# A table of shifts gives each engine its own order of the first layer's items

## What was changed

Each engine asks `plan0` for its own order. Every item has a time, its slot plus 1/64 for each place in it; `MOVED` adds a shift in slots for a kind of item on an engine, and the list is sorted by that time. Three items become several: the pair and the gate fall into a g and an l half, the gate's clips and its silu are items of their own, and the q times k products of a window slot (qk) are parted from its evictions. Operations, operands, buffers and semaphores stay as they were. TensorE's turns at the shared bank still go by the order of `plan0("PE")`.

```diff
+MOVED = {'POOL': {('window', 11): 0.1, 'send': -3.6, ('tail', 2): 0.6}, 'DVE': {('tail', 1): 0.3, 'yev': 1.3, ('window', 14): -1.5, ('qk', 9): 1.5, ('window', 18): 0.1, ('qk', 6): 1}, 'PE': {('pair', 0): -0.3, 'down_e': 1.8, ('tail', 6): -2, ('tail', 5): -0.3}, 'ACT': {('tail', 6): -2, ('tail', 2): 0.6, ('tail', 5): -0.3, ('window', 3): 0.6}}
+
+def plan0(engine):
...
         for n in range(FRONT):
             slots[PERIOD * b + n].append(("window", b, n))
+            if n in CHUNK_AT:
+                slots[PERIOD * b + n].append(("qk", b, n))
...
         if k >= B:
             slots[at - 1].append(("sorted", k))
-        slots[at].append(("pair", k))
-        slots[at + 1].append(("gate", k))
+        slots[at] += [("pair", k, 0), ("pair", k, 1)]
+        slots[at + 1] += [("gate", k, 0), ("gate", k, 1), ("clip", k), ("silu", k)]
         slots[at + 2].append(("act", k))
         slots[at + 3].append(("down_e", k))
         slots[at + 4].append(("yev", k))
         at += (3,3,3)[k % 3]
-    for items in slots:
-        out += items
-    return out
+    moved = MOVED.get(engine, {})
+    timed = []
+    for n, items in enumerate(slots):
+        for i, item in enumerate(items):
+            kind = item[0::2] if item[0] in ("window", "qk", "tail", "pair", "gate") else item[0]
+            timed.append((n + i / 64 + moved.get(kind, 0), item))
+    return out + [item for _, item in sorted(timed, key=lambda t: t[0])]
...
-        first, second = plan0(), plan1()
+        first, second = plan0("PE"), plan1()
...
-            for what, *a in first:                      # each engine's loop, here TensorE's
+            for what, *a in plan0("PE"):
...
-            def pair_up(k):
+            def pair_up(k, pair):
...
-                for pair, (used, full) in enumerate((("gused", "gpair"), ("lused", "lpair"))):
-                    if k:
-                        pe.wait_ge(sem[used], k)
-                    for m in range(2):
-                        at = 128 * (2 * pair + m)
-                        ins = pe.matmul(PS[:, 2 * pair + m, :], w[:, at:at + 128], x, start=True, stop=True)
-                    signal(ins, full)
+                if k:
+                    pe.wait_ge(sem[("gused", "lused")[pair]], k)
+                for m in range(2):
+                    at = 128 * (2 * pair + m)
+                    ins = pe.matmul(PS[:, 2 * pair + m, :], w[:, at:at + 128], x, start=True, stop=True)
+                signal(ins, ("gpair", "lpair")[pair])
...
+            def products(b, n):                         # VectorE, taken out of window(b, n)
+                base = NCHUNK * b
+                if n == min(CHUNK_AT):
+                    dve.wait_ge(sem["qkv_sb"], 2 * b + 2)
+                for c in range(*CHUNK_AT[n]):
+                    r, w, m = CHUNKS[c]
+                    q, kk = (QKV[r][:, b % 2, j, :].rearrange("p (w q) -> p w q", q=WIN[r])[:, w:w + m] for j in range(2))
+                    full = [128, m, WIN[r], WIN[r]]
+                    if c >= 2:
+                        dve.wait_ge(sem["S"], base + c - 1)
+                    dst = G[:, c % 2, 0:m * WIN[r] ** 2].rearrange("p (w q k) -> p w q k", w=m, q=WIN[r])
+                    go("prod", dve.tensor_tensor(dst, bc(q, full, 3), bc(kk, full, 2), ALU.mult))
```

More of the change, by code:

```diff
@@ L55 @@
 BLOCKS_AT = 92
-def plan0():
+MOVED = {'POOL': {('window', 11): 0.1, 'send': -3.6, ('tail', 2): 0.6}, 'DVE': {('tail', 1): 0.3, 'yev': 1.3, ('window', 14): -1.5, ('qk', 9): 1.5, ('window', 18): 0.1, ('qk', 6): 1}, 'PE': {('pair', 0): -0.3, 'down_e': 1.8, ('tail', 6): -2, ('tail', 5): -0.3}, 'ACT': {('tail', 6): -2, ('tail', 2): 0.6, ('tail', 5): -0.3, ('window', 3): 0.6}}
+def plan0(engine):
     out = []
@@ L481, in split @@
                     load(STAGE[:, 1], A["w3"][e + 1], "staged")
-            for what, *a in first:
-                if what == "pair":
-                    passing(*a)
+            for what, *a in plan0("SP"):
+                if (what, *a[1:]) == ("pair", 0):
+                    passing(a[0])
                 elif what == "yev" and a[0] >= B:
@@ L661, in tail @@
                     signal(ins, "aux_full")
-            def pair_up(k):
+            def pair_up(k, pair):
                 w, x = (WS0, XNT[:, k]) if k < B else (WB[:, (k - B) % 4], XST[:, k % 2])
-                if k >= B:
+                if k >= B and pair == 0:
                     j = k - B
@@ L922, in tail, with gate, silu @@
                        bias=FB1[:, c:c + 1])
-            def gate(k):
+            def gate(k, s):
                 bias = WS0[:, 512:516] if k < B else WB[:, (k - B) % 4, 512:516]
[L926 to L930, removed]
+                act.wait_ge(sem[("gpair", "lpair")[s]], k + 1)
+                if k:
+                    act.wait_ge(sem[("gused", "lused")[s]], k)
+                go(("h3g", "h3l")[s], H3[:, s, :], PS[:, 2 * s + 1, :], ACT.Identity, bias=bias[:, 2 * s + 1:2 * s + 2])
+            def silu(k):
                 act.wait_ge(sem["gg"], k + 1)
@@ L940, in split @@
                 go("split_hi", SPH[:], STAGE[:], ACT.Copy)
-            for what, *a in first:
+            for what, *a in plan0("ACT"):
                 if what == "norm":
@@ L963, in _ @@
                     gate(*a)
+                elif what == "silu":
+                    silu(*a)
                 elif what == "split":
@@ L1115, in window @@
                     go("wpv1", ins)
-            for what, *a in first:
+            for what, *a in plan0("POOL"):
                 if what == "stats":
@@ L1345, in window_out @@
                 go(f"wout{r}", dve.tensor_tensor(WO[r][:], WO[r][:], WM[r][:], ALU.mult))
+            def products(b, n):
[10 more added lines that the diff above has]
+                    go("prod", dve.tensor_tensor(dst, bc(q, full, 3), bc(kk, full, 2), ALU.mult))
             def window(b, n):
                 base = NCHUNK * b
[L1349 to L1352, removed]
+                if n - 2 in CHUNK_AT:
+                    for c in range(*CHUNK_AT[n - 2]):
                         r, w, m = CHUNKS[c]
@@ L1363, in window @@
                         dve.wait_ge(sem["S_sb"], base + c + 1)
[L1364 to L1371, removed]
                 if n == 10:
@@ L1406, in tail, with gate, clip @@
                     dve.sem_inc(sem["s_done"], 1)
-            def gate(k):
+            def gate(k, s):
                 bias = WS0[:, 512:516] if k < B else WB[:, (k - B) % 4, 512:516]
[L1410 to L1416, removed]
+                dve.wait_ge(sem[("gpair", "lpair")[s]], k + 1)
+                dve.wait_ge(sem[("h3g", "h3l")[s]], k + 1)
+                if k >= 2:
+                    dve.wait_ge(sem["a"], k - 1)
+                go(("gused", "lused")[s], dve.scalar_tensor_tensor(UL[:, k % 2, s, :], PS[:, 2 * s, :],
+                                                                   bias[:, 2 * s:2 * s + 1], H3[:, s, :],
+                                                                   ALU.add, ALU.mult))
+            def clip(k):
                 dve.wait_ge(sem["gused"], k + 1)
@@ L1461, in _ @@
             init(dve.memset(ONES[:], 1.0))
-            for what, *a in first:
+            for what, *a in plan0("DVE"):
                 if what == "stats":
@@ L1493, in _ @@
                     window(*a)
+                elif what == "qk":
+                    products(*a)
                 elif what == "tail":
@@ L1497, in _ @@
                     gate(*a)
+                elif what == "clip":
+                    clip(*a)
                 elif what == "act":
```

## What the kernel has to compute

```python
# windowed attention, two branches of 32 channels, 8 heads of 4; windows of 10 and 20, shifted by 5 and 10
xi = rmsnorm(x @ down_w + down_b, norm1_w)
q, k, v = xw @ qkv_w + qkv_b            # per window
attn = softmax(einsum('bnqhd,bnkhd->bnhqk', q * scale, k) + bias + amask)
out  = einsum('bnhqk,bnkhd->bnqhd', attn, v) @ pw + pb
x = x + concat(o1, o2) @ up_w + up_b
h = rmsnorm(x, norm2_w)
s = x + gelu(h @ ffn_w1 + ffn_b1) @ ffn_w2 + ffn_b2
# experts: a shared one, and the best 2 of 8 for each token
h1, h3 = x @ w1 + b1, x @ w3 + b3       # 128 -> 256
u = h1 * h3
g, l = minimum(u[::2], 7), clip(u[1::2], -7, 7)
y = (g * sigmoid(1.702 * g) * (l + 1)) @ w2 + b2
```

## Baseline

| what | value |
|---|---|
| time, median of 3 | 1690.67 us (1688.75 to 1697.45) |
| profiled execution, its time | 1694.64 us |
| its span | 1692.8 us |
| busy TensorE / VectorE / ScalarE / GpSimd | 1126.0 / 1084.2 / 681.9 / 502.4 us |
| mean granted clock of TensorE | 0.76 |

### Profiler output for the unedited kernel

One profiled execution on the slowest core, in us unless ns is written; L12 is line 12 of the kernel. 1 busy time (PEld: TensorE's weight loads), 2 busy tenths in 40 slices (PEclk: granted clock), 3 DMA queues, 4 the chain that ended last, 5 costly groups with the idle time before them and its releaser, 6 DMA issues.

```text
span 1692.8 us, 16891 instructions
## 1 busy us (share of the span) xinstructions
PE 1126.0 (67%) x5366; PEld 607.9 (36%) x5366; DVE 1084.2 (64%) x1815; ACT 681.9 (40%) x1166; POOL 502.4 (30%) x513
## 2 busy tenths in 40 slices
PE   4455554655655666224366587899998778787885
PEld 4322233333433334102222232588862323232221
DVE  4378857776766663327677675566666868787861
ACT  1023143343343343022133456344446665667663
POOL 2308862232232230323543157200011302213110
PEclk9986766777777777655556777899987777888885
DMA  8301221212212121142303034565523334363400
GB/s 270 125 7 62 68 63 63 70 44 69 70 44 70 58 62 41 32 60 35 60 26 53 14 71 117 133 204 193 198 88 63 51 45 57 44 85 42 71 21 6
DMA packets 73866, 125.08 MB, mean 74 GB/s; under 512 B 13553, under 2 KB 31154, under 8 KB 73778
## 3 DMA queue, kind: packets, MB, share of 16 engines
q1 hardware_dynamic: 65586, 107.22, 25.7%
q0 software_dynamic: 8192, 16.79, 3.9%
HBM read 57.81 MB, written 40.37 MB: 58 GB/s over the span
## 4 chain that ended last, share of the span: by engine, by line
PE 41%; DVE 18%; POOL 13%; ACT 10%; issue 9%; DMA 3%; SPq 2%; DVEq 0%; ACTq 0%; POOLq 0%
PE PS L674 6%; PE PS L816 6%; PE PS L773 6%; PE PS L793 4%; POOL XS1D L1185 4%; POOL XS0D L1140 4%; PE PS L835 4%; PE PS L625 3%; ACT P L883 3%; PE PS L753 2%; POOL YG L1169 2%; DVE MX L1577 2%; PE PS L692 2%; PE PS L739 2%; DMA KS<-MAG 2%
## 5 line engine op out<-in xcount | busy, mean ns | idle before, releaser
L1577 DVE TENSOR_REDUCE MX<-PS 128x1 f32<-128x512 f32 x512 | 323.9, 685 | 134.5 <-PE PS L753 126.8
L883 ACT ACTIVATE P<-PS 128x512 f32<-128x512 f32 x512 | 278.0, 596 | 196.0 <-PE PS L793 193.9
L793 PE MATMUL PS<-QS,KS 50*128 50x512 f32 x512 | 140.9, 547 | 106.2 <-ACT P L883 100.5
L753 PE MATMUL PS<-KS,QS 48*128 48x512 f32 x512 | 151.4, 589 | 58.1 <-DVE MX L1577 31.9
L773 PE MATMUL PS<-P,V 128*32 128x512 f32 x1024 | 185.7, 808 | 0.0
L625 PE MATMUL PS<-G,HEADSUM 128*128 128x400 f32 (+2 forms) x160 | 93.0, 720 | 93.4 <-DVE WS L1362 93.3
L1169 POOL DMA_INDIRECT A<-Y1D,POS x64 | 73.4, 1147 | 270.8 <-DMA Y1D<-YE 179.3
L753 PEld LDWEIGHTS PS<-KS,QS 48*128 48x128 f32 x512 | 59.0, 228 | 214.8 <-DVE MX L1577 105.4
L793 PEld LDWEIGHTS PS<-QS,KS 50*128 50x128 f32 x512 | 61.3, 236 | 168.1 <-ACT P L883 144.4
L1371 DVE TENSOR_TENSOR G<-QKV 128x400 f32<-128x400 f32 (+1 forms) x80 | 58.5, 749 | 73.7 <-PE PS L625 73.2
L816 PE MATMUL PS<-XRH,WH 128*128 128x512 f32 (+1 forms) x276 | 104.2, 419 | 0.0
(11 more groups left out here) (211 smaller groups left out, 2112.4 us busy)
## 6 DMA issues: line engine op xcount, KB each, us to landing
WH<-W1SD SPq DMA_DIRECT2D x23, 704.0 KB, 4.4
QS<-EH SPq DMA_DIRECT2D x64, 128.0 KB, 4.3
KS<-EH SPq DMA_DIRECT2D x64, 128.0 KB, 6.2
WB<-in_wb SPq DMA_DIRECT2D x23, 322.0 KB, 2.7
XS<-XS0D SPq DMA_DIRECT2D x23, 256.0 KB, 2.7
Y0D<-YE SPq DMA_DIRECT2D x23, 256.0 KB, 2.0
XS<-XS1D SPq DMA_DIRECT2D x23, 256.0 KB, 3.7
Y1D<-YE SPq DMA_DIRECT2D x23, 256.0 KB, 2.7
```

The lines of the kernel that those rows point to most:

```text
L753: signal(pe.matmul(PS[:, s % 4, :], QS[rows, u % 3, hp, 128 * t:128 * t + 128], KS[rows, u % 3, hp, :], start=True, stop=True), "ms")
L793: signal(pe.matmul(PS[:, 4 + s % 2, :], KS[rows, u % 3, hp, 128 * k:128 * k + 128], QS[rows, u % 3, hp, :], start=True, stop=True), "st")
L883: act.activation(*a, **k).then_inc(sem[name], 1)
L1577: go("mx", dve.tensor_reduce(MX[:, u % 2, t, 4 * par + hp:4 * par + hp + 1], PS[:, s % 4, :], AX.X, ALU.max))
```

## Expected

The first layer's period was taken as bound by engines waiting in fixed order, none full. Of 124 us of VectorE's waits, a little over half goes, about a quarter of that returns: some 50 us less, 1641 us, range 1605 to 1684.

## Timing with the edit

New time over old: 0.944, so faster.

The changed kernel takes 1595.8 us (median of 10, 1591.3 to 1603.5) against 1691.5 us before, a ratio of 0.944 with a 95% interval of 0.941 to 0.947: 5.6%, or about 95 us, faster.

The account below looks back on a forecast made before the run.

Parts of the forecast that it names:

- That nothing is removed, that no engine is full, and that VectorE's idle time is the reserve: First layer's 64.8 us period: engines wait in fixed order; VectorE's idle 61 of 200 us is what better order could remove.
- A little over half of three waits gone, a quarter of that given back: VectorE's waits for head sums, up-projection and scales, 124 us together; net of new waits, some 50 us less.
- That the addition behind its slot's evictions and the later products take the waits out: VectorE, first layer: other work fills the waits for head sums (64.2 us) and up-projection (41.3 us; 6.28 us gap mostly filled).
- That the feed-forward and the down-projection should leave TensorE's queue: TensorE, first layer: they move from where a window's head sums stand behind them; no separate size given.
- The sends, moved earlier, cost nothing: Sends move earlier in the order, at a cost of nothing.
- The rival, that TensorE stops at the late products and holds back the pairs: VectorE and ScalarE lose their gain at the gates: 2 us more in eight periods, 1707 us; chance of slower 0.08.

## Review

### Why the prediction was wrong in size

**The cause of the measured 95 us.** The shifts let four engines that walk their queues in order stop less for each other in the first layer: VectorE's idle time there falls from 212.9 to 112.3 us, its busy time grows by 6.5 us, and the stretch is 94.1 us shorter. The splitting of the items does nothing (all shifts zero: 1688.3 us, ratio 1.001). Of the 94.1 us, 17.1 come before the first sorted pass is out and 77.0 in the 22 passes after it. And in these the two halves of the table need each other: between the first and the last pass, VectorE's shifts alone bring 25.2 us, all others alone 23.3, both together 77.0. That this loop of waits, taken as a whole, held the time is shown; which single stop of it held how much is not.

**That nothing is removed, that no engine is full, and that VectorE's idle time is the reserve: right.** The period fell from 64.8 to 51.2 us, and almost all of it was idle time.

**"A little over half of three waits gone, a quarter of that given back": the step that failed.** The forecast took 124 us of VectorE's waits (head sums 64.2, up-projection 41.3, scales 18.5), let some 66 go and put 16 back, which makes 50. Measured, they fell to 19.6 us: 104.4 us or 84% went. About a quarter of that, 27.4 us, did come back in new waits, though not as it was told: 16.9 us for ScalarE's copy of q, k and v, 10.5 us for head sums to evict. And waits of VectorE that the forecast left at nothing, above all for the copy before the gate (20.0 to 3.5 us) and for the way out (10.4 to 2.2 us), fell by 18.2 us on balance. 104 less 27 plus 18 is 95. So the term that was mis-sized is the share of the waits that goes, and a term was missing. The "little over half" rested on no row.

**That the addition behind its slot's evictions and the later products take the waits out: wrong, though the waits went.** With these three shifts of VectorE put back and all others kept, the kernel took 1601.1 us, ratio 0.950 against 0.944 with intervals that overlap, its first layer 536.4 us against 535.9, and the waits still were only 15.9 us for head sums and 9.2 us for the up-projection. A wait that VectorE shows was one station of a loop through three engines, and the prediction read only VectorE's. In the kernel before, TensorE works without a stop from 462.6 to 472.8 us while VectorE stands 6.28 us for the up-projection. VectorE then does the addition, the slot's other work and the gate. ScalarE has stood 7.61 us for that gate's clip, TensorE stands 9.37 us for ScalarE, and its matmuls come late again:

```profile
480.17 0.63 ACT L883 ACTIVATE UL<-UL 128x512 f32<-128x512 f32 x1 [7.61 <-DVE UL L1419]
```

```profile
485.35 2.93 PE L612 MATMUL PS<-XIT,WQKV 64*32 64x130 f32 x48 [9.37 <-ACT XIT L883]
```

In all, TensorE stood 71.9 us for ScalarE's copy of the transposed input and 76.2 us for evictions. The chain of the kernel before shows ScalarE's part: silu, squares, a table load, the exponentials and the copy come one after the other, and only then the projection (L612) and the pair (L674).

```profile
480.17 0.63 ACT UL L883
480.80 1.17 ACT H L915 x8
481.99 1.28 ACT L883
483.28 1.29 ACT WS L883
484.57 0.57 ACT XIT L891
485.14 0.17 ACT XIT L883
...
485.35 2.93 PE PS L612 x48
...
490.28 3.99 PE PS L674 x8
```

The chain of the changed kernel at the same place has half of the pair (L683) ahead of the projection (L622), and the copy is there in time. Ahead of the pair stand 2.20 us in which TensorE waits for nothing that the profile shows:

```profile
425.54 2.20 issue
427.74 3.54 PE PS L683 x4
431.28 1.52 PE PS L622 x48
432.80 1.93 PE PS L683 x4
```

With the pair's place on TensorE, and the copy's and the squares' on ScalarE, put back alone, 24 us were lost (1618.4 us). But that the stop for this copy was the root of the loop is not shown, and two runs speak against it. With just these three shifts and one more of VectorE (window 14), TensorE's wait for the copy was down to 10.1 us, and VectorE still waited 49.6 us for head sums and 32.1 us for the up-projection (1659.5 us): the stop had moved to ScalarE's next copy, that of the sorted rows, 51.6 us. And with the addition and the products put back TensorE stood 49.6 us for that copy, and nothing was lost in the first layer.

**That the feed-forward and the down-projection should leave TensorE's queue: worth 16 us, but not for the reason given.** With them and VectorE's way out put back, the kernel took 1611.1 us. The head sums that were to stand behind them cost VectorE only 15.4 us, where they cost 12.5; of the 18.8 us that the first layer was longer, 12.6 were VectorE's operations taking longer and 6.2 its waits.

**What the prediction did not see: window 14.** VectorE's sum, product with v and output of the small windows, 5.8 us a batch, moved ahead of the scaling of h, fill the time in which ScalarE and GpSimd make the scales. Put back alone, the wait for the scales rose from 7.1 to 38.8 us and the time to 1614.5 us. That is twice the 18.5 us of the kernel before: the table also puts the squares and the scales themselves 0.6 slots later, and window 14 seems in part to make good what that costs (no run parts the two). Moved alone in the old order it was worth nothing, 1690.3 us: the wait for the scales went from 18.5 to 1.9 us, and that for exponentials, which ScalarE still did behind the squares, from 4.6 to 23.4 us.

**"The sends, moved earlier, cost nothing": not quite, though more may come of them than they cost.** GpSimd now has more of them ahead of its first subtraction of maxima, which starts at 148.3 us instead of 141.0. ScalarE's exponentials stand 12.53 us for it, its copy of q, k and v stands behind them, and VectorE waits 11.45 us for that copy, once, at 158.2 us; this is most of the 16.9 us above. On the other side the last send starts at 208.6 us instead of 234.1, and TensorE's wait of 13.1 us for the first sorted rows is gone. The first sorted pass is out at 265.6 to 272.3 us in the six profiles with GpSimd's shifts and at 277.8 to 285.4 in the five without. No run moved the sends alone, so their share of these 17 us isn't shown.

**The rival, that TensorE stops at the late products and holds back the pairs:** the stop is there, 43.0 us in the full table, but the gates don't lose by it (VectorE's waits for pairs and their copies 33.1 us before, 19.0 after). With VectorE's shifts alone it was 62.6 us, and only 25 us of gain were left.

**The clock.** TensorE was granted 0.85 instead of 0.75 and needed 19.3 us less for its matmuls. That is a part of the picture and not the main cause. With all but VectorE's shifts TensorE had 0.81 and was busy 354.4 us; with the whole table but for the shifts of the pair, the copy and the squares it had 0.82 and was busy 355.3 us; and the first layer took 592.0 us in the one and 558.4 in the other. How much of the 95 us the clock gave isn't shown.

What stays open: which single shifts of VectorE besides window 14 carry its 62 us in the full table (ratio 0.981 without, 0.944 with). The addition and the products are worth at most some 10 (nothing in the first layer of the profile) and window 14 some 16 when taken out by themselves; yev was only put back together with TensorE's side. The rest is either in them together or in how they replace each other, and that wasn't tried.

### What to carry to other kernels

Where in-order engines wait for each other in a loop, a wait that one engine shows can be one station of the loop: read every engine's waits over the same stretch, follow the stop back until it comes round, and take a shift out of the finished kernel before it is given the credit. A stop that stays need not cost anything, either: TensorE's 49.6 us in one of these runs did not. Here reordering paid as a whole table, not in single moves: a move worth 16 us in the full table was worth nothing alone, and two halves that brought 25 and 23 us brought 77 together, so a change that does nothing by itself isn't to be dropped before its partners are in. Idle time of the busiest engine, here 34% of the stretch, is the bound of what an order can give as long as its operations keep their durations, and nearly half of it was to be had.

### What the runs showed of the hardware

An operation of VectorE that reads two operands in SBUF can be held up by GpSimd's. With VectorE's shifts alone, one subtraction (L1393), started 0.6 us into a group of seven GpSimd operations, took 6.55 us, and ended 1.4 us after the group; in the kernel before all eight took 1.51 us. The timeline of that kernel, VectorE and then GpSimd:

```profile
139.57 6.55 DVE L1393 TENSOR_TENSOR WS<-WS,WM 128x1300 f32<-128x1300 f32 x1
```

```profile
138.97 5.78 POOL L1118 TENSOR_TENSOR WS<-WS,WM 128x400 f32<-128x400 f32 x7
```

Where it started 0.6 us before the end of such a group, in the same kernel at 278.34 us, it took 2.01 us and the group 6.32 us instead of 5.78. The products of q and k took 960 ns on average in the changed kernel's first layer and 769 ns before; the reductions and the evictions from PSUM did not change (2283 ns beside 2283, 597 beside 597). Four products beside a running GpSimd group took 4.57 us (at 495.70 us of the changed kernel), two beside none of its arithmetic 1.06 us (at 158.22 us). The order decides what falls beside what: VectorE's busy time for the same operations was between 415.4 and 436.2 us in these runs, and with VectorE's shifts alone 19.1 of the 43.8 us of idle time taken out went back into it. By the Trainium skill, "SBUF — State Buffer", sections "Who interferes with whom" and "Summary: rules for kernel authors", VectorE with two SBUF inputs contends with a GpSimd instruction that reads SBUF, the one that is issued second stands until the other ends, and a reduction on this chip never contends; the rows agree, except that the 6.55 us lasted for the rest of a group of seven instructions and not for one.

TensorE was slower behind a stop: the 48 matmuls of the qkv projection took 2.93 us behind 9.37 us of idle time in the kernel before, at a granted clock of 0.50 (1.2 GHz), and 1.52 us in the chain of the changed one, at 1.00 (2.4 GHz), where 3.54 us of the pair's matmuls stand ahead of them, granted 0.55.
